# The last block of the oscillator stage in halves, and matmuls with an unused result ahead of three stretches of TensorE work

## The edit

Three things are edited. In the last oscillator block the outputs, squares, gates, transposes, projections and additions are done in two halves of two tiles each, and each half has banks of its own for outputs, transposed values and projections. Six bfloat16 matmuls of 128x512 from `ident_bf` and `mask_bf`, whose result nothing reads, stand before the last block's outputs. Six more stand at the start of TensorE's part of the norms k = 1 and k = 2. A semaphore `masks_cast` tells that their operands are there.

```diff
@@ normalise_and_transpose, TensorE
+            if k in (1, 2):
+                for _ in range(6):
+                    pe.matmul(r.banks[0][:, :], r.ident_bf[:, :], r.mask_bf[:, 0:BT], start=True, stop=True, skip_group_check=True)
             for i, t in enumerate(tiles):
                 pe.wait_ge(sem.x_normed, k * TILES + i + 1)
@@ oscillators
+    HB = TB // 2
+    LAST = BLOCKS - 1
+    o_last, turned_last, aout_last = (o_ps[1], banks[2]), (banks[3], banks[0]), (banks[1], o_ps[0])
@@ TensorE
+            def outputs_half(h):
+                if h == 0:
+                    pe.wait_ge(sem.o_squared, TB * (LAST - 1))
+                    pe.wait_ge(sem.o_gated, LAST - 1)
+                    pe.wait_ge(sem.masks_cast, 2)
+                    keep_busy(o_last[0], 6)
+                    pe.wait_ge(sem.unrotated, 2 * LAST + 2)
+                else:
+                    pe.wait_ge(sem.driven, 2 * LAST + 2)
+                for i, t in enumerate(last_tiles(h)):
...
+            def turn_half(h):
+                pe.wait_ge(sem.o_gated, LAST + h + 1)
...
+            def project_half(h):
+                pe.wait_ge(sem.oT_copied, LAST + h + 1)
+                if h == 1:
+                    pe.wait_ge(sem.o_gated, LAST)
...
-            for b in range(BLOCKS):
+            for b in range(LAST):
                 if b + 2 < BLOCKS:
                     drives(b + 2)
                 outputs(b)
                 if b >= 1:
                     turn(b - 1)
                     project(b - 1)
-            turn(BLOCKS - 1)
-            project(BLOCKS - 1)
+            outputs_half(0)
+            outputs_half(1)
+            turn(LAST - 1)
+            turn_half(0)
+            project(LAST - 1)
+            turn_half(1)
+            project_half(0)
+            project_half(1)
@@ ScalarE
-            for b in range(BLOCKS):
+            for b in range(LAST):
                 deviations(b)
                 if b >= 1:
                     copy_turned(b - 1)
-            copy_turned(BLOCKS - 1)
+            deviations_half(0)
+            deviations_half(1)
+            copy_turned(LAST - 1)
+            copy_turned_half(0)
+            copy_turned_half(1)
@@ VectorE
+            def gate_half(h):
+                tiles = last_tiles(h)
+                dve.wait_ge(sem.o_squared, tiles[-1] + 1)
+                dve.wait_ge(sem.silu_ready, BLOCKS)
+                dve.wait_ge(sem.o_turned, LAST)
...
-            gate(BLOCKS - 1)
-            add_to_x(BLOCKS - 2)
-            add_to_x(BLOCKS - 1)
+            gate_half(0)
+            gate_half(1)
+            add_to_x(LAST - 1)
+            add_half(0)
+            add_half(1)
```

More of the change, by code:

```diff
@@ L146, in oscillators, with last_tiles @@
     TB = BT // P
+    HB = TB // 2
+    LAST = BLOCKS - 1
+    o_last, turned_last, aout_last = (o_ps[1], banks[2]), (banks[3], banks[0]), (banks[1], o_ps[0])
+    def last_tiles(h):
+        return range(TB * LAST + HB * h, TB * LAST + HB * (h + 1))
     def both(table):
@@ L242, in project, with keep_busy @@
                 mm.then_inc(sem.aout_made, 1)
+            def keep_busy(bank, times):
+                for _ in range(times):
+                    pe.matmul(bank[:, :], r.ident_bf[:, :], r.mask_bf[:, 0:BT], start=True, stop=True, skip_group_check=True)
+            def outputs_half(h):
[8 more added lines that the diff above has]
+                for i, t in enumerate(last_tiles(h)):
+                    tok = slice((t % TB) * P, (t % TB + 1) * P)
+                    to = o_last[h][:, i * P:(i + 1) * P]
+                    for j, (part, c) in enumerate(((0, 0), (1, 0), (0, 1), (1, 1))):
+                        pe.matmul(to, r.y_parts[:, LAST % 2, part, c, tok], r.bcT[:, 2 + c, :], start=j == 0, stop=False)
+                    mm = pe.matmul(to, xiT[:, t * P:(t + 1) * P], r.diag_d[:, :], start=False, stop=True)
+                mm.then_inc(sem.o_made, 1)
+            def turn_half(h):
+                pe.wait_ge(sem.o_gated, LAST + h + 1)
+                for i in range(HB):
+                    at = (HB * h + i) * P
+                    mm = pe.transpose(turned_last[h][:, i * P:(i + 1) * P], r.gated[:, at:at + P], r.ident[:, :])
+                mm.then_inc(sem.o_turned, 1)
+            def project_half(h):
+                pe.wait_ge(sem.oT_copied, LAST + h + 1)
+                if h == 1:
+                    pe.wait_ge(sem.o_gated, LAST)
+                for i in range(HB):
+                    at = (HB * h + i) * P
+                    mm = pe.matmul(aout_last[h][:, i * P:(i + 1) * P], r.gatedT[:, at:at + P], r.wAT[:, 2, :], start=True, stop=True)
+                mm.then_inc(sem.aout_made, 1)
             pe.wait_ge(sem.wA_loaded, 80)
@@ L303, in _ @@
             act.wait_ge(sem.masks_loaded, 16)
-            act.copy(r.ident_bf[:, :], r.ident[:, :])
-            act.copy(r.mask_bf[:, :], r.mask_f[:, :])
+            act.copy(r.ident_bf[:, :], r.ident[:, :]).then_inc(sem.masks_cast, 1)
+            act.copy(r.mask_bf[:, :], r.mask_f[:, :]).then_inc(sem.masks_cast, 1)
             act.copy(r.causal_bf[:, :, :], r.causal_f[:, :, :])
@@ L321, in copy_turned, with deviations_half, copy_turned_half @@
                 act.copy(r.gatedT[:, :], turned_ps[:, :]).then_inc(sem.oT_copied, 1)
-            for b in range(BLOCKS):
+            def deviations_half(h):
+                act.wait_ge(sem.o_made, LAST + h + 1)
+                tiles = last_tiles(h)
+                for i, t in enumerate(tiles):
+                    act.activation(r.sq_junk[:, HB * h + i, :], o_last[h][:, i * P:(i + 1) * P], ACT.Square, accum_out=r.o_ss[:, t:t + 1]
+                                   ).then_inc(sem.o_squared, 1)
+                act.wait_ge(sem.o_squared, tiles[-1] + 1)
+                act.activation(r.std[:, tiles[0]:tiles[-1] + 1], r.o_ss[:, tiles[0]:tiles[-1] + 1], ACT.Sqrt, bias=r.eps[:, 0:1], scale=1.0 / P
+                               ).then_inc(sem.o_std, 1)
+            def copy_turned_half(h):
+                act.wait_ge(sem.o_turned, LAST + h + 1)
+                act.wait_ge(sem.aout_made, LAST)
+                act.copy(r.gatedT[:, HB * P * h:HB * P * (h + 1)], turned_last[h][:, 0:HB * P]).then_inc(sem.oT_copied, 1)
+            for b in range(LAST):
                 deviations(b)
@@ L453, in add_to_x, with add_half @@
                     dve.bn_stats(r.stats[:, t, :], r.x[:, t, :]).then_inc(sem.stats, 1)
+            def gate_half(h):
+                tiles = last_tiles(h)
+                dve.wait_ge(sem.o_squared, tiles[-1] + 1)
+                dve.wait_ge(sem.silu_ready, BLOCKS)
+                dve.wait_ge(sem.o_turned, LAST)
+                at = slice(HB * P * h, HB * P * (h + 1))
+                dve.tensor_tensor(r.gated[:, at], o_last[h][:, 0:HB * P], r.silu[:, tiles[0] * P:(tiles[-1] + 1) * P], ALU.mult).then_inc(sem.o_gated, 1)
+                dve.wait_ge(sem.o_std, LAST + h + 1)
+                dve.reciprocal(r.rstd[:, tiles[0]:tiles[-1] + 1], r.std[:, tiles[0]:tiles[-1] + 1]).then_inc(sem.o_rstd, 1)
+            def add_half(h):
+                dve.wait_ge(sem.o_rstd, LAST + h + 1)
+                dve.wait_ge(sem.aout_made, LAST + h + 1)
+                for i, t in enumerate(last_tiles(h)):
+                    dve.scalar_tensor_tensor(r.x[:, t, :], aout_last[h][:, i * P:(i + 1) * P], r.rstd[:, t:t + 1], r.x[:, t, :], ALU.mult, ALU.add
+                                             ).then_inc(sem.x_added, 1)
+                for t in last_tiles(h):
+                    dve.wait_ge(sem.x_added, t + 1)
+                    dve.bn_stats(r.stats[:, t, :], r.x[:, t, :]).then_inc(sem.stats, 1)
             for b in range(BLOCKS):
@@ L1697, in semaphores @@
     sem.upper_queries_stacked = ctx.enter_context(nc.semaphore("upper_queries_stacked"))
+    sem.masks_cast = ctx.enter_context(nc.semaphore("masks_cast"))
     sem.v_made = ctx.enter_context(nc.semaphore("v_made"))
```

## What the kernel has to compute

```python
def linoss(x, B, C, A_diag, dt_p, D):        # oscillators: recurrence over the tokens
    A, dt = relu(A_diag), sigmoid(dt_p)
    S = 1 / (1 + dt * dt * A)
    bu = einsum('bth,phc->btpc', x, B)
    z1 = S * z - dt * A * S * y + dt * S * bu[t]
    y1 = dt * S * z + S * y + dt * dt * S * bu[t]
    return y_re @ C_re.T - y_im @ C_im.T + x * D

def L0_attn(h):
    o = linoss(h @ Wi.T, ...)
    g = h @ Wg.T
    o = o * rsqrt(mean(o * o) + 1e-5) * norm_weight
    return (o * silu(g)) @ Wo.T

x = x + L0_attn(layernorm(x))                # oscillators
x = x + experts(layernorm(x))                # a router of 128 columns and 8 experts
x = x + causal_attention(layernorm(x))       # 16 heads of 8
x = x + windowed_and_mlp(layernorm(x))       # six layers
```

## Where the time went without the edit

| | |
|---|---|
| median of 3 runs | 964.16 us (963.19 to 972.13) |
| the profiled execution | 967.98 us |
| its span, core 7, the slowest | 966.0 us |
| spans of the cores 0 to 7 | 956.0, 947.4, 947.6, 951.2, 962.7, 953.8, 954.9, 966.0 us |
| their mean granted clocks | 0.905, 0.906, 0.910, 0.908, 0.897, 0.909, 0.909, 0.892 |
| busy on core 7: TensorE (PE), VectorE (DVE), ScalarE (ACT) | 805.7 (83%), 620.6 (64%), 534.7 (55%) us |

### One profiled run, no edit

How to read it: one execution, slowest core, us unless ns; L and a number is a source line. 1 busy time by engine, 2 the same in 40 slices (tenths; PEclk the granted TensorE clock), 3 DMA queues, 4 the chain that set the end, 5 groups by cost and what they waited for, 6 DMA issues and landing times. The chain is left out here.

```text
span 966.0 us, 18357 instructions; the slowest of 8 cores (947.4 to 966.0 us)
## 1 busy us (share of the span) xinstructions
PE 805.7 (83%) x6391; PEld 439.4 (45%) x6391; DVE 620.6 (64%) x1630; ACT 534.7 (55%) x1514; POOL 207.4 (21%) x255
## 2 busy tenths in 40 slices
PE   2667799677899999997898989888889889878987
PEld 1356333321223332333455645554564556556565
DVE  4996578667677787705664485656656655764673
ACT  2311377403455555564775477657756755775673
POOL 0100100100300000000552054405512630550430
PEclk9887599755899999997898898998999998999898
DMA  5100050032300000002420072006205301510210
GB/s 117 36 1 1 8 158 0 15 64 42 46 1 1 2 1 1 2 1 75 133 50 14 9 177 56 20 21 172 53 2 138 81 17 55 137 32 13 51 39 6
DMA packets 31557, 44.63 MB, mean 46 GB/s; under 512 B 7187, under 2 KB 27254, under 8 KB 30566
## 3 DMA queue, kind: packets, MB, share of 16 engines
q1 hardware_dynamic: 29292, 42.72, 18.6%
q10 hardware_dynamic: 1470, 0.57, 0.3%
q0 software_dynamic: 704, 0.18, 0.1%
HBM read 20.48 MB, written 0.13 MB: 21 GB/s over the span
## 5 line engine op out<-in xcount | busy, mean ns | idle before, releaser
L931 DVE TENSOR_REDUCE part_max<-psum 128x1 f32<-128x512 f32 (+3 forms) x256 | 148.7, 635 | 48.6 <-PE psum L797 45.9
L919 ACT ACTIVATE weights<-psum 128x936 f32<-128x936 f32 (+3 forms) x128 | 109.5, 885 | 92.7 <-PE psum L826 69.2
L1302 ACT ACTIVATE probs<-psum,neg_max,q_scale 128x86 f32<-128x86 f32 (+5 forms) x320 | 129.8, 422 | 45.1 <-DVE neg_max L1384 45.0
L1355 DVE TENSOR_TENSOR products<-psum,tabs 128x464 f32<-128x464 f32 (+5 forms) x192 | 89.6, 526 | 52.1 <-ACT sq_k L1272 37.6
L1440 POOL TENSOR_TENSOR probs<-probs,inv_sums 128x344 f32<-128x344 f32 (+5 forms) x96 | 63.8, 665 | 112.2 <-DVE inv_sums L1393 77.0
L1143 PE MATMUL psum<-ys,w_qk 128*128 128x464 f32 (+5 forms) x192 | 79.1, 538 | 8.8 <-PEq L1471 6.5
L797 PE MATMUL psum<-k_all,q_all 49*128 49x512 bf16 (+3 forms) x256 | 63.0, 411 | 23.4 <-DVE part_max L931 20.0
L1220 PE MATMUL psum<-turned_sb,v_win 86*64 86x54 f32 (+5 forms) x1280 | 56.9, 232 | 29.4 <-DVE turned_sb L1401 28.6
L1155 PE MATMUL psum<-w_v,ys 128*86 128x512 f32 (+5 forms) x160 | 79.6, 622 | 0.0
L1401 DVE COPY turned_sb<-psum 86x512 f32<-86x512 f32 (+5 forms) x96 | 56.8, 592 | 31.4 <-PE psum L1205 31.2
L1220 PEld LDWEIGHTS psum<-turned_sb,v_win 86*64 86x64 f32 (+5 forms) x1280 | 50.7, 144 | 40.7 <-DVE turned_sb L1401 39.1
(11 more groups left out here) (240 smaller groups left out, 1492.1 us busy)
## 6 DMA issues: line engine op xcount, KB each, us to landing
w_qk<-in_w_qk SPq DMA_DIRECT2D x6, 1024.0 KB
swapped<-products SPq DMA_DIRECT2D x32, 116.0 KB, 2.3
swapped<-products SPq DMA_DIRECT2D x32, 108.0 KB, 2.3
swapped<-products SPq DMA_DIRECT2D x32, 98.0 KB, 2.2
w_v<-in_w_v SPq DMA_DIRECT2D x6, 512.0 KB
wo<-in_w_out SPq DMA_DIRECT2D x6, 512.0 KB
swapped<-products SPq DMA_DIRECT2D x32, 90.5 KB, 2.2
swapped<-products SPq DMA_DIRECT2D x32, 81.5 KB, 2.2
```

Source lines behind the costliest of these rows:

```text
L919: act.activation(r.weights[:, g % 4, :, q0:BT], r.pairs[g % 2][:, :, q0:BT], ACT.Exp).then_inc(sem.exp_done, 1)
L931: dve.tensor_reduce(r.part_max[:, half, qt, kb:kb + 1], slot_bank(slot)[:, 0:max_keys(qt, kb)], AX.X, ALU.max).then_inc(sem.slot_taken, 1)
L1302: e = act.activation(r.probs[:, n % 3, part, g * kc:(g + 1) * kc], s_ps[part][:, g * kc:(g + 1) * kc], ACT.Exp, bias=r.neg_max[:, n % 2, i ...
L1355: dve.tensor_tensor(r.products[:, n % 2, j, x0:WIN], bank[:, 0:WIN - x0], r.tabs[:, s, j, x0:WIN], ALU.mult).then_inc(sem.multiplied, 1)
```

## Measured

New time over old: 0.9885, so faster.

The changed kernel took 957.26 us (median of 4 runs, 953.55 to 959.44); the kernel before, run beside it, 967.75 us (963.19 to 972.13). The ratio is 0.9885, with a 95% interval of 0.9841 to 0.9929. With the experiments the kernel before was timed 25 times more on one chip, at a median of 967.52 us.

A forecast was written before the change was run, and what follows sets the result against it. TensorE and VectorE taking turns were the bound, with TensorE at its lower clock in the slowest core's experts. Core 7 would lose 10 us, to 956, leaving core 4 slowest at 958 us, about 6 below 964.16; range 949 to 966.

The forecast's parts named there:

- The time: Whole kernel: 958 us, range 949 to 966, about 6 us off 964.16; faster by over 1% had chance 0.27.
- Within 1%: Whole kernel: the changed time lies within 1% of the time before; chance 0.66.
- The last block: Last oscillator block's outputs: 2.5 us from mask matmuls in the idle time keeping the clock up, 1 us from the halves.
- The experts: Experts on core 7: mask matmuls in the norm ahead bring the clock up early, gaining 5 of 7.9 us.
- The projections: Projections behind the second norm, partly at the lower clock on cores 7 and 1: 1.5 us gained.
- Core 4 would stay slow at full clock in its experts, and set the end at 958 us: Core 4, at 962.7 us with experts already at full clock, gains only 4 to 5 us and becomes the slowest.
- The way to the other side: Low-clock masks delay transposes and outputs, later stretches shift clock phase: about 966 us; slower by over 1% had chance 0.07.

## Looking back

### Why the prediction was right in its time and wrong in two of its steps

The main cause of the gain, as far as it was located, is TensorE's clock in two stretches that TensorE limits, the last oscillator block's outputs and the causal projections. The mask matmuls (the bfloat16 matmuls whose result nothing reads) raise it there: in the mean of the eight cores they are worth 1.7 us in the last block and 1.9 in the projections, 3.6 us of the 5.6 by which the mean core got faster, and the halves are worth 1.2. With the mask matmuls alone and the last block in one piece the kernel took 957.26 us, a ratio of 0.9906 (0.9870 to 0.9941); with the halves alone it took 964.84 us, 0.9984 (0.9942 to 1.0026), which can't be told from no change. Two parts stay open. With the masks alone the mean core gained 6.7 us, of which 3.1 lie outside these two stretches; and the slowest core of the changed kernel gained 10.5 us, of which no cause was shown for the 4.9 beyond the mean core's.

- **The time.** 958 us was forecast, with a range of 949 to 966, and 957.26 was measured. The gain was forecast as about 6 us from 964.16, and it was about 10: the kernel before took 967.75 us beside the changed one, and 967.52 in 25 more runs. Within 1% had the highest chance (0.66), and the ratio of 0.9885 (0.9841 to 0.9929) has its centre past that bound. So the number was met in part by luck: the gain was too small by about as much as the starting time was too low. The 958 was besides a span of core 4, 8 us below the 966.0 us of core 7, set against a median of device times; the profiled execution took 967.98 us for that span of 966.0.
- **The last block: 2.5 us from filling the idle time before its outputs, so that the clock stays up, and 1 from the halves.** The mechanism was right. On core 7, the core this was read from, the outputs went from 7.46 to 4.77 us and the block from 15.5 to 11.6, 3.9 us against 3.5. Over the eight cores the block went from 14.5 to 11.6. With the masks alone it was 12.8, with the halves alone 13.5, so that the masks are worth 1.7 and the halves 1.2 behind them. The Trainium skill, in "TensorE: Matmul & The Clock Gate", under "What's actually happening", says that the low rate is the resting state and that activity releases it. In this stretch the trace agrees: after 2.29 us of idle time the first eight matmuls took 2.07 us, and with that time partly filled 1.16 us. In the experts it agrees less: there a busy TensorE was held at the low rate for 16.9 us.
- **The experts: 5 of 7.9 us on core 7. This step failed.** The forecast said that six mask matmuls at the start of the norm ahead would bring the clock up early. At full clock the experts take 58.6 us. Core 7's experts took 66.3 us before and 66.1 after, and the mean of the eight cores went from 61.3 to 61.8. Without those masks it was 63.3, with three of eight cores at 58.6 either way. The masks run at the norm's start and are followed by transposes at VectorE's pace; behind these the clock fell again, to 0.50 for the 16.9 us from 104.5 us on core 7. With a mask matmul behind each transpose and two behind the last, the experts took 58.6 us on all eight cores. That kernel took 951.10 us in four runs, too few to tell its whole time from the changed kernel's. The burst stood in the right stage but ended too early in it.
- **The projections: 1.5 us from the masks in the norm ahead of them.** Right in mechanism, too small. They went from 21.3 to 18.9 us. With the second norm's masks alone they took 19.4, so these masks carry 1.9 of the 2.4 us. The rest is not separated from chance: without any masks they took 21.3, 21.6 and 20.4 us in three profiles, and with this norm's masks 18.9 to 19.5 us in five.
- **Core 4 would stay slow at full clock in its experts, and set the end at 958 us. This step failed too.** It took a core's share of low clock in one profile as that core's own. In the profiled execution of the changed kernel core 4 was indeed the slowest, at 955.2 us, but its experts had gone from 58.8 to 63.3 us; in the three other runs the cores 1, 7 and 6 were. In another profile of the unchanged kernel core 1 was the slowest (963.9 us), which had been the fastest. Adding up one core's stages and comparing it with another's was not a forecast of the slowest.
- **What the sum left out.** The mean of the eight cores fell by 5.6 us (952.6 to 947.0), close to the 5.0 us read from the edited stages. The slowest core fell by 10.5 us (964.8 to 954.3): it stood 12.2 us above the mean before and 7.3 after. The other 4.9 us are thus a closer field of cores. In ten runs of the masks alone the distance was 9.6 us, in nine of the halves alone 10.7. That it shrank was measured; why was not found, and with three runs of the changed kernel its size is uncertain. What the scatter goes with is seen in the part behind the projections, which no edit touched: over the 64 cores of eight profiles each us at the lower clock goes with 0.37 us more (correlation 0.89).
- **The way to the other side**, masks at the lower clock that delay the work behind them, with about 966 us, did not come with the change: the first norm went from 7.5 to 7.3 us in the mean. With the transposes filled as well a part of it came: on a core whose clock was at 0.50 in the norm, the norm took 9.6 us.

### What to carry to other kernels

Put matmuls that nobody reads where TensorE idles just before a stretch that it limits itself, and let them reach up to that stretch: a burst that ended before slower-paced work was worth nothing here behind it. Where the metric is the slowest of eight cores, read stage durations on all eight and in more than one execution before a core's low clock is taken for its own; an edit is then judged by the stage it changes, for which one profile is enough where its eight cores agree, and the end by the mean of the cores beside the slowest.

### What the runs showed of the hardware that was not expected

**A clock that stays low under full load.** The experts keep TensorE busy without a gap in the profile, and still the clock stayed at 0.50 for 16.9 us on core 7 of the changed kernel. Without the mask matmuls ahead of the experts it was longer on core 7. The columns are stretch, length, busy time of PE, PEld, DVE, ACT and POOL with instructions, granted clock, DMA share and GB/s; the experts begin at 102.30:

```profile
97.10:102.30 5.20, 4.29 (x16) 2.90 (x17) 3.75 (x15) 2.35 (x4) 0.00 (x0) 0.50 0.00 0
102.30:126.00 23.70, 23.70 (x36) 7.14 (x36) 10.60 (x40) 9.32 (x33) 3.74 (x4) 0.51 0.39 99
126.00:140.00 14.00, 14.00 (x41) 5.13 (x40) 11.02 (x42) 10.71 (x41) 0.00 (x0) 1.00 0.35 119
```

That the clock is really low is seen from the pace. The router's matmuls of the first and of the second token tile, on core 4 of the changed kernel and then on core 2:

```profile
102.50 0.76 PE L606 MATMUL psum<-wgate,hT 128*128 128x128 f32 x2 [0.92 <-PEq L97]
...
108.49 0.80 PE L606 MATMUL psum<-wgate,hT 128*128 128x128 f32 x2
```

```profile
102.83 0.46 PE L606 MATMUL psum<-wgate,hT 128*128 128x128 f32 x2 [0.92 <-PEq L97]
...
106.12 0.49 PE L606 MATMUL psum<-wgate,hT 128*128 128x128 f32 x2
```

A tile takes 5.99 us on the one and 3.29 on the other. The Trainium skill, in "TensorE: Matmul & The Clock Gate", under "Seeing it yourself", warns that the records of the gate can be unreliable; here the pace of the tiles agrees with them. Four of eight cores of the unchanged kernel's second profile lost some 7 us to this (66.2 to 66.4 us against 58.8). What ends the low stretch was not found: no run changed the experts' own matmuls. That no core enters the experts in it if mask matmuls keep TensorE busy up to them is shown, on all eight cores of one profile.

**Only two levels.** Every stretch shown stood at 0.50 or at 1.00 or between them by mixture. The records of the granted clock in all eight profiles, 2068 on the 64 cores, hold these two values and no other.
